# Two of the four pair chunks of layer 1 in three fp32r passes, with side jobs at other steps

### What is the reference?

```python
def _cin_forward(inputs, filters):          # inputs (B=512, F=32, D=32)
    x0 = inputs
    prev = inputs
    outs = []
    for W in filters:                       # (1, 32*32, 128), then (1, 32*128, 128)
        z = jnp.einsum('bhd,bmd->bhmd', x0, prev)
        b, h, m, d = z.shape
        z = z.reshape(b, h * m, d)
        cur = jnp.einsum('bpd,pn->bnd', z, W[0])
        cur = jax.nn.relu(cur)
        prev = cur
        outs.append(cur)
    result = jnp.concatenate(outs, axis=1)
    return jnp.sum(result, axis=-1)
e = jnp.stack([tbl_h[ids[:, h]] for h in range(32)], axis=1)     # shortened
z = _L0_rec_ref(e, L0_rec_filter_0, L0_rec_filter_1)
...
h = jnp.concatenate([z, dense_ctx], axis=1)
h = jnp.maximum(h @ W_top1 + b_top1, 0.0)
h = jnp.maximum(h @ W_top2 + b_top2, 0.0)
y = h @ W_top3
```

### What was edited?

The pair chunks 0 and 1 of layer 1 are no longer one full fp32 matmul each. ScalarE rounds `z[:, 0:2]` to fp32r (`z_hi`), VectorE subtracts (`z_lo`), the filter chunk is split the same way once at the start, and TensorE takes high by high, low by high and high by low. Chunks 2 and 3 stay fp32 and come first. The first unit is as before.

```diff
+SPLIT = 2
+LAYER1_ORDER = [2, 3, 0, 1, LAST]
-AT_PRODUCT = [2, 5, 8]
-AT_LAYER1 = [7, 9, 11, 13, 18]
-AT_HI5, AT_LO5, AT_HI, AT_LO, AT_Z1 = 10, 12, 20, 22, 23
-AT_TRANSPOSE, AT_EVACUATE, AT_COPY = 17, 17, 0
+AT_PRODUCT = [1, 4, 9]
+AT_Z_HI, AT_Z_LO = 3, 6
+AT_LAYER1 = [9, 11, 13, 14, 19]
+AT_HI5, AT_LO5, AT_HI, AT_LO, AT_Z1 = 11, 13, 21, 23, 26
+AT_TRANSPOSE, AT_EVACUATE, AT_COPY = 18, 18, 0
...
             def layer1(unit, c, first=False):
-                if c == 0 and not first:
+                starts = c == (0 if first else LAYER1_ORDER[0])
+                if starts and not first:
...
-                if c < LAST:
+                if c < SPLIT and not first:
+                    pe.wait_ge(z_lo_done, unit)
+                    for f0_part, z_part in ((f0_hi, z_hi), (f0_lo, z_hi), (f0_hi, z_lo)):
+                        nc.tensor.matmul(cur_ps[:, :], f0_part[:, c, :], z_part[:, c, :], start=False, stop=False)
+                elif c < LAST:
...
-                    nc.tensor.matmul(cur_ps[:, :], f0[:, c, :], z[:, c, :], start=(c == 0), stop=False)
+                    nc.tensor.matmul(cur_ps[:, :], f0[:, c, :], z[:, c, :], start=starts, stop=False)
...
                         if look and q in AT_LAYER1:
-                            layer1(unit + 1, AT_LAYER1.index(q))
+                            layer1(unit + 1, LAYER1_ORDER[AT_LAYER1.index(q)])
...
+            def split_z(unit):                       # ScalarE
+                act.wait_ge(products, unit * NP + 1)
+                nc.scalar.copy(z_hi[:, :, :], z[:, 0:SPLIT, :]).then_inc(z_hi_done, 1)
...
+                        if look and q == AT_Z_HI:
+                            split_z(unit + 1)
...
+            def rest_of_z(unit):                     # VectorE
+                dve.wait_ge(z_hi_done, unit)
+                nc.vector.tensor_tensor(z_lo[:, :, :], z[:, 0:SPLIT, :], z_hi[:, :, :].bitcast(f32),
+                                        ALU.subtract).then_inc(z_lo_done, 1)
...
+            nc.vector.tensor_copy(f0_hi[:, :, :], f0[:, 0:SPLIT, :]).then_inc(f0_hi_done, 1)
+            dve.wait_ge(f0_hi_done, 1)
+            nc.vector.tensor_tensor(f0_lo[:, :, :], f0[:, 0:SPLIT, :], f0_hi[:, :, :].bitcast(f32),
+                                    ALU.subtract).then_inc(f0_split, 1)
...
+                        if look and q == AT_Z_LO:
+                            rest_of_z(unit + 1)
```

More of the change, by code:

```diff
@@ L100, in tower @@
         zp = sb("zp", [P, W], f32r)
+        z_hi = sb("z_hi", [P, SPLIT, W], f32r)
+        z_lo = sb("z_lo", [P, SPLIT, W], f32r)
+        f0_hi = sb("f0_hi", [P, SPLIT, FEATS], f32r)
+        f0_lo = sb("f0_lo", [P, SPLIT, FEATS], f32r)
         f1_hi = sb("f1_hi", [P, FIELDS * FEATS], f32r)
@@ L176, in tower @@
         products = sem("products")
+        f0_hi_done = sem("f0_hi_done")
+        f0_split = sem("f0_split")
+        z_hi_done = sem("z_hi_done")
+        z_lo_done = sem("z_lo_done")
         hi5_done = sem("hi5_done")
@@ L359, in _ @@
             pe.wait_ge(f0_parted, 3)
+            pe.wait_ge(f0_split, 1)
             for c in range(CHUNKS + 1):
@@ L614, in _ @@
             nc.vector.tensor_copy(f0[0:FIELDS, 0, :], fa[0:FIELDS, 0, :]).then_inc(f0_folded, 1)
+            dve.wait_ge(f0_folded, 2)
+            nc.vector.tensor_copy(f0_hi[:, :, :], f0[:, 0:SPLIT, :]).then_inc(f0_hi_done, 1)
+            dve.wait_ge(f0_hi_done, 1)
+            nc.vector.tensor_tensor(f0_lo[:, :, :], f0[:, 0:SPLIT, :], f0_hi[:, :, :].bitcast(f32),
+                                    ALU.subtract).then_inc(f0_split, 1)
             dve.wait_ge(f0_parted, 1)
```

### What did one profiled run look like?

The page is one execution under the profiler, slowest core; times in us unless marked ns, Lnnn a source line. Parts: engine busy times, 40 slices in busy tenths (PEclk is TensorE's granted clock), DMA queues, the critical chain, the costliest instruction groups (busy, mean ns, idle before and its releaser), DMA issues.

```text
span 901.3 us, 13715 instructions
## 1 busy us (share of the span) xinstructions
PE 847.8 (94%) x3467; PEld 644.0 (71%) x3467; DVE 760.1 (84%) x2299; ACT 653.1 (72%) x2202; POOL 706.5 (78%) x394
## 2 busy tenths in 40 slices
PE   0089999999999999999999999999999999999998
PEld 0067777777777777777777777777777777777784
DVE  2078888899988888999888899998888989888883
ACT  2067777778787777778777777877877777777783
POOL 6716999999667999999667899899876677667783
DMA  6023312222222122333321223323112222221000
GB/s 194 13 76 80 80 51 57 64 74 79 76 77 78 41 57 70 78 82 78 77 63 47 55 74 80 81 79 82 50 45 65 71 77 76 76 77 54 23 1 0
DMA packets 47731, 59.92 MB, mean 66 GB/s; under 512 B 11433, under 2 KB 22185, under 8 KB 47658
## 3 DMA queue, kind: packets, MB, share of 16 engines
q1 hardware_dynamic: 43562, 56.99, 23.4%
q0 software_dynamic: 4096, 2.11, 1.5%
HBM read 54.99 MB, written 4.07 MB: 66 GB/s over the span
## 4 chain that ended last, share of the span: by engine, by line
PE 85%; DVE 8%; POOL 3%; issue 2%; ACT 1%; DMA 0%
PE y_ps L393 23%; PE y_ps L391 23%; PE y_ps L392 23%; PE cur_ps L341 13%; DVE scaled L673 5%; POOL rows L276 3%; DVE z L597 1%; DVE z L554 1%; PE cur_ps L344 1%; PE y_ps L433 1%; DVE cur_lo L573 1%; DVE z L583 0%; PE y_ps L416 0%; PE a_ps L331 0%; PE y_ps L424 0%
## 5 line engine op out<-in xcount | busy, mean ns | idle before, releaser
L521 ACT ACTIVATE scaled<-y_ps,x 128x128 f32<-128x128 f32 x2048 | 586.5, 375 | 163.2 <-PE y_ps L393 159.8
L673 DVE SCALAR_TENSOR_TENSOR scaled<-y_ps,x,scaled 128x128 f32<-128x128 f32 x2048 | 564.7, 343 | 84.6 <-PE y_ps L393 79.2
L298 POOL TENSOR_TENSOR scaled<-scaled 128x2048 f32<-128x2048 f32 (+2 forms) x192 | 532.3, 2772 | 119.8 <-DVE scaled L673 87.2
L391 PE MATMUL y_ps<-f_hi,cur_hi 128*128 128x512 f32 x1024 | 452.2, 442 | 1.6 <-DVE cur_lo L573 1.6
L393 PE MATMUL y_ps<-f_hi,cur_lo 128*128 128x512 f32 x1024 | 400.1, 391 | 0.0
L392 PE MATMUL y_ps<-f_lo,cur_hi 128*128 128x512 f32 x1024 | 399.8, 390 | 0.0
L391 PEld LDWEIGHTS y_ps<-f_hi,cur_hi 128*128 128x128 f32 x1024 | 192.3, 188 | 70.7 <-DVE scaled L673 30.8
L392 PEld LDWEIGHTS y_ps<-f_lo,cur_hi 128*128 128x128 f32 x1024 | 192.4, 188 | 64.8 <-issue 29.8
L393 PEld LDWEIGHTS y_ps<-f_hi,cur_lo 128*128 128x128 f32 x1024 | 192.2, 188 | 41.1
L341 PE MATMUL cur_ps<-z,f 128*128 128x512 f32 x256 | 131.5, 596 | 2.3 <-DVE z L554 1.7
L276 POOL DMA_INDIRECT rows<-tbl,ids_next x96 | 91.3, 951 | 27.1 <-issue 18.7
(11 more groups left out here) (61 smaller groups left out, 215.0 us busy)
## 6 DMA issues: line engine op xcount, KB each, us to landing
b_rows<-xt_dram SPq DMA_DIRECT2D x248, 128.0 KB, 2.6
a_rows<-xt_dram SPq DMA_DIRECT2D x124, 64.0 KB, 1.9
b_rows<-xt_dram SPq DMA_DIRECT2D x124, 64.0 KB
xt_dram<-xt SPq DMA_DIRECT2D x62, 64.0 KB
rows<-tbl,ids_next POOLq DMA_INDIRECT x96
wt_sb<-wt SPq DMA_DIRECT2D x2, 512.0 KB, 7.6
rows<-tbl,ids_all POOLq DMA_INDIRECT x32
scaled<-w1a SPq DMA_DIRECT2D x1, 256.0 KB, 2.8
```

What stands on the lines that cost most here:

```text
L298: nc.gpsimd.tensor_tensor(t[:, :, 0:half, :], t[:, :, 0:half, :], t[:, :, n - half:n, :], ALU.add).then_inc(pool_chain, 1)
L391: nc.tensor.matmul(bank, hi, f1_hi[:, cols], start=True, stop=False)
L521: mul = nc.scalar.mul(scaled[:, (u % 2) * J + j, row + r, :], y_ps[step % YB][:, r, :], x[:, u, j, h:h + 1])
L673: nc.vector.scalar_tensor_tensor(a, y_ps[step % YB][:, r, :], x[:, u, j, h:h + 1], a, ALU.mult, ALU.add).then_inc(macs, 1)
```

### How long did it take before?

| | |
|---|---|
| time, median of 3 runs | 902.7 us (901.52 to 903.18) |
| the profiled execution: its time / its span | 903.08 us / 901.3 us |
| granted TensorE clock | 1.0 of full |
| busy, share of the span | PE 94%, DVE 84%, ACT 72%, POOL 78% |
| one unit, 465.60 to 491.20 us: span, PE, DVE, ACT, POOL busy | 25.60, 25.60, 22.66, 20.18, 18.09 us |
| product of two chunks on DVE, 128x1024 | 1.21 us, twice a unit |
| chain that ended last | PE 85%, DVE 8%, POOL 3%, issue 2%, ACT 1% |

### What happened to the run time?

The edit cost 2.0% of the run time.

The changed kernel took 920.3 us (median of 4 runs, 919.46 to 920.79) against 902.42 us before: ratio 1.0195, interval 1.0181 to 1.0209. The profiled execution took 919.46 us, its span is 917.6 us, the granted clock 1.0. Forecast was 905.5 us with a range to 914.

The account below looks back on a forecast made before the run. The prediction took TensorE to bound every unit, 25.60 us. A 0.5 us stall less 0.36 us saved, over 31 units, gave +4 us on 902.42; it forecast 905.5 us, range 890 to 914.

Parts of the forecast that it names:

- The sum of the terms, +4: Over 31 units, a TensorE stall of 0.5 us less a saving of 0.36 us each: +4 us, slightly slower.
- TensorE bounds the kernel in every unit: Whole kernel: TensorE is busy without a gap, 25.60 us a unit, and would want 25.2 after the change.
- The passes save 0.36 us a unit, 11 us: Layer 1, two chunks in each of 31 units: three fp32r passes take 0.69 us a chunk instead of 0.87.
- The subtraction waits until POOL's add ends: On VectorE: the new subtraction, reading and writing SBUF only, stands still until POOL's running instruction ends.
- The wait is 1.3 us: Subtraction comes 5.7 us after VectorE releases POOL; POOL's second add runs from 4.61 to 7.03: a 1.3 us wait.
- VectorE's idle time is used up and TensorE stalls 0.5 us a unit, by the six banks: Before step 13: VectorE's added 2.5 us takes all its idle time; six banks let TensorE run only 2.3 us ahead.
- The way to the other side, no wait and 892 us: Subtraction without waiting for POOL costs 1.2 us, VectorE keeps over 1 us idle, full 11 us gain; faster had chance 0.40.

### Why was the prediction wrong?

The direction was right (slower), the size not: +3 us forecast, +18 measured. (The sum of the terms, +4, gives 906.7 us; the forecast of 905.5 shades it.) The direction came by luck: the stall that was counted in every unit was not there, and the two costs that were there had not been counted.

The main cause of the slowdown is the subtraction `z_lo = z - z_hi`, whose two inputs both lie in SBUF. It and POOL's adds hold each other up: the subtraction stands until the running add ends, and POOL's next add stands until the subtraction ends. With its first input taken from PSUM instead, its place and size kept, the kernel took 906.88 us, 0.35% over the kernel before instead of 1.95%: 14 us. The loss lies where POOL's gathers leave POOL no slack: there POOL's round of work, and with it the unit, grew from 26.2 to 27.1 us. The second cause, 10 us, is the order of the chunks: moves and order alone took 913.74 us, and 903.28 us with the old order put back. Against both stands the gain of the passes, 6 us (913.74 to 907.78 us). Taken one after another, in ratios to the kernel before: moves and order +1.1%, passes with ScalarE's copy -0.7%, subtraction without hindrance 0.0%, its mutual wait with POOL +1.6%. These are differences of one chain of runs, so they add up to the measured 1.95% whatever the causes are, and each holds for its place in the chain.

- **"TensorE bounds the kernel in every unit", 25.60 us.** Wrong, and the root of the rest. I read one unit without gathers. Units with three gathers behind each half unit's sums take 26.2 us in the kernel before, and POOL's adds, sums and gathers follow one another in them without a wait for another engine; its round was 26.23 us. TensorE shows 26.06 of 26.20 us busy there, though its instructions are those of the 25.6 us unit: its busy time did not tell that it was held up.
- **The passes save 0.36 us a unit, 11 us.** The size of one chunk was right: 0.69 us, and units without gathers fell from 25.7 to 25.3. But with POOL's round at 26.2 us nothing of it shows in units with gathers, which took 26.2 us with and without the passes, so 6 us came.
- **The subtraction waits until POOL's add ends.** Right. The Trainium skill says it too, "SBUF — State Buffer", section "Who interferes with whom": a VectorE instruction with two SBUF inputs contends with a GpSimd instruction that reads SBUF, and one with at most one such input, outside the 2-port performance modes, does not. The traces agree: 1.21 to 5.03 us with two such inputs, 1.21 or 1.22 in each of 31 with one.
- **The wait is 1.3 us.** It averaged 2.3 (3.48 - 1.21). Without gathers it was 1.8. In ten units, in or next to the stretches with gathers, it was 3.5 to 3.8, since POOL starts its adds late there, behind its gathers, 0.7 us ahead of the subtraction instead of 5.1.
- **VectorE's idle time is used up and TensorE stalls 0.5 us a unit, by the six banks.** This term, 31 x (0.5 - 0.36) = +4, is the step that failed. The waits of TensorE's matmuls for VectorE to empty a bank came to 0.5 us in the whole changed kernel. Without the gathers of the later sample tiles VectorE was left 2.9 us of idle time in 410, the subtraction took 3.0 to 3.1 us from the second unit on, and half of the units took 25.3, as fast as units without gathers do with no subtraction at all: there its wait cost nothing. The price is paid in the units with gathers, on the other side of the mutual wait, which I left out: POOL's run of adds grew from 8.44 to 9.31 us, in a round that had no slack, and each such unit from 26.2 to 27.1. That POOL's round alone sets the length of such a unit shows in two places where the subtraction took a bare 1.21 us and VectorE had 1.8 us idle. In the changed kernel, where it fell under gathers, the round was 26.54 us and the unit 26.55. With POOL's adds in halves, which lengthened the round by themselves, round and unit were 27.2. In ten units of the changed kernel TensorE did stand, 0.8 to 1.2 us and 11.1 us in all, but for `z_lo` itself, behind subtractions of 4.7 to 5.0 us. The page "SBUF — State Buffer" of the Trainium skill says, in "Summary: rules for kernel authors", that of such a pair the second to issue fully blocks until the first finishes; that fits the growth of POOL's adds as well.
- **The order of the chunks was not priced.** With chunk 2 first, TensorE needs VectorE's second product at step 9 in place of the first at step 7. An estimate from the lengths of steps and products: counted from VectorE's last step of the unit before, the first product ended after a step and a product, 2.3 us; the second ends after two steps and two products, 4.6. TensorE's two steps later give back only 1.4, so the deadline is 0.9 us tighter. In the kernel with the moves alone TensorE stood for a product 18 times, up to 0.6 us and 7.8 us in all; with the old order, never; in the changed kernel 13 times, 7.4 us.
- **The way to the other side, no wait and 892 us.** The subtraction without its wait gave 907 us; the missing 15 us are the order and POOL's 26.2 us rounds.

Open: in units with gathers the 3.8 us wait of VectorE, which leaves it 27.04 of 27.13 us busy, TensorE's wait for `z_lo` and POOL's longer round come together. POOL's round was shown to be enough by itself, not that a wait of 3.8 us would be harmless if POOL had slack. The order of the chunks was priced only with all chunks in full fp32; what it costs beside the passes and the subtraction was not measured.

### What carries over to other kernels?

Before pricing a change from one period of the trace, find which kinds of period there are and which engine never waits in each: a few tenths saved on the engine that bounds one kind are worth nothing in the other. When two engines can hold each other up, price both sides, and first the one whose chain has no slack, though the other may stand much longer. When the order of consumers changes, check each consumer's new deadline against its producer's end, instead of totals of busy time.

### What was unexpected of the hardware?

- A 128x1024 fp32 subtraction on VectorE took 1.21 or 1.22 us with one input in PSUM in all 31 cases, 30 of them beside a POOL add, and 1.21 to 5.03 us with both in SBUF.
- Under POOL's gathers, instructions of about 0.95 us that only issue indirect DMAs, the same subtraction with both inputs in SBUF took 1.21 us. With POOL's adds in halves it did so at 352.84 us, between gathers at 352.74 and 353.99, and these kept their length, 0.94 and 0.95 us. But in the changed kernel two gathers that began 0.3 us before such a subtraction ended took 1.16 and 1.17 us, and none of the other 94 took over 1.0.
- Cutting each of POOL's adds in two cost only 0.47 us in a run of three (8.44 to 8.91 us, and 8.79 to 9.25 in the other run of the round). Yet in a round without slack these 0.93 us were as much as the shorter waits had given: the time fell by 0.4%.
